# Two transformer layers on one core: who adds the last block's probability sums, and where the work around the end of attention stands

## The diff under test

In each pass, all eight additions of the last block are made by VectorE, the odd ones one step after their probabilities (capped at the last step). The four output products and the two pairs of norm chunks stand one step later, and the bias additions and GpSimd's inverse deviation are moved to suit. The total of the last but one pair is made in step 63, that of the last pair in step 65, behind the last values, not in the forward stage. ScalarE copies the totals out at the end of attention. VectorE inverts them after the first split of the forward stage, not before it.

```diff
--- before.py
+++ after.py
@@ -39,9 +39,9 @@
 L0_CHUNKS, L1_CHUNKS = 24, 21
 MAX_AT = (4, 6, 8, 10, 12, 14, 16, 18, 20, 22, 24, 26, 28, 30, 32)
 MAX_AT_K = (0, 2, 5, 7, 9, 11, 14, 16, 18, 20, 23, 25, 27, 29, 32)
-WO_AT = 52
-LN2_AT = 59
-BIAS_AT = (49, 49, 50, 51, 53, 54, 55, 56)
+WO_AT = 53
+LN2_AT = 60
+BIAS_AT = (49, 49, 50, 51, 53, 54, 56, 56)
 TURNS = ((("k", 1, 0), -1, 1, 5), (("k", 1, 1), 3, 3, 10), (("q", 0, 1), 11, 13, 29), (("q", 1, 1), 25, 27, 57))
 
 
@@ -79,11 +79,19 @@
 
 def totals_step(i, pair):
 
+    if pair >= SUMS // 2 - 2:
+        return STEPS - 1 if pair == SUMS // 2 - 2 else STEPS + 1
     return 2 * pair + (3 if layer(i) == 0 and pair < 2 else 4)
 
 
 def by_vector(m):
-    return m in (SUMS - 3, SUMS - 1)
+
+    return m >= SUMS - 8
+
+
+def vector_step(m):
+
+    return min(sum_unit(m) // 2 + m % 2, STEPS - 1)
 
 
 
@@ -749,7 +757,7 @@
                     for tt, at_ in enumerate(BIAS_AT):
                         if layer(i) == 0 and m == at_:
                             add_bias(i, tt)
-                    if m == 53:
+                    if m == 56:
                         deviation("ln2", i, 0)
                     if m >= 8 and m % 8 == NORM_AT:
                         normalise(i, m // 8 - 1)
@@ -1023,9 +1031,7 @@
                         some(maxima[3:] if fills else maxima[4:])
                     if LAG <= u < UNITS + LAG:
                         values(i, u - LAG)
-                    if s == STEPS + 1:
-                        totals(i, SUMS - 4)
-                    for pair in range(SUMS // 2 - 2):
+                    for pair in range(SUMS // 2):
                         if s == totals_step(i, pair):
                             totals(i, 2 * pair)
                     some(rows_at(i, s))
@@ -1052,8 +1058,6 @@
                                        [ring[:, j % RING, 1024 * l + P * c:1024 * l + P * c + P] for l in range(2)],
                                        [aT[:, l, c, half] for l in range(2)], c == 0, c == C - 1)
                         mm.then_inc(f1_mm.sem, 1)
-                    if n == 0:
-                        totals(i, SUMS - 2)
                     keys = narrow_forward(i, n)
                     some(keys[0:1] if spread(keys) else ())
                     if n >= 1:
@@ -1282,6 +1286,7 @@
                     if i == 3 and u == 92:
                         load_qkv()
                 o_copy(i, 7)
+                d_copy(i, 7)
 
             def narrow(key):
                 if key[0] in ("ln1", "ln2"):
@@ -1307,8 +1312,6 @@
                         act.dma_start(dst, src).then_inc(done, 16)
                     if i == 3 and n == 5:
                         load_wo()
-                    if n == 0:
-                        d_copy(i, 7)
                     if n < 2:
                         finish(i, 6 + n)
                     if j < NB:
@@ -1546,14 +1549,13 @@
                     if blk >= 1 and s % 8 == INVERT_AT:
                         invert(i, blk - 1)
                     for m in range(8 * blk, 8 * blk + 8):
-                        if by_vector(m) and sum_unit(m) // 2 == s:
+                        if by_vector(m) and vector_step(m) == s:
                             add_probs(i, m)
                     for q, (st, ch) in enumerate(here):
                         if s == st:
                             split_low(i, q, 0)
                         if s == st + 1:
                             split_low(i, q, 1)
-                invert_last(i)
                 if i == 3:
                     scales_1()
 
@@ -1600,6 +1602,8 @@
                         split(i, n)
                     else:
                         output(i, 1)
+                    if n == 0:
+                        invert_last(i)
                     if n == 4:
                         norm_apply("ln2", i, 1)
                     if j < NB:
```

## The program it belongs to

```python
h = ada_norm(x, cond)                       # layer 0; layer 1: ln(x) * (1 + sc1) + sh1
scores = einsum('bhqd,bhkd->bhqk', q, k) / sqrt(32)
attn = softmax(scores)                      # row maximum, exp, row total, inverse
out = einsum('bhqk,bhkd->bhqd', attn, v)
x = x + out @ wo (+ bo)                     # layer 1: x + g1 * (out @ wo.T)
h = ada_norm(x, cond)                       # ln2
x = x + gelu(h @ w1 + b1) @ w2 + b2         # layer 1: gated by g2
```

## Baseline

| what | value |
|---|---|
| time, median of 3 | 4036.52 us (4033.8 to 4041.73) |
| profiled execution: time, span | 4039.97 us, 4038.1 us |
| TensorE busy | 3800.2 us (94%) |
| VectorE busy | 2466.3 us (61%) |
| ScalarE busy | 1603.3 us (40%) |
| GpSimd busy | 1711.6 us (42%) |
| additions on GpSimd, L702, x496 | 1175.6 us, mean 2384 ns |
| chain that ended last: TensorE, VectorE, GpSimd | 80%, 9%, 4% of the span |
| granted TensorE clock, mean | 0.975 |

### Profiler output for the unedited kernel

How to read it: one execution, slowest core, us unless ns; L and a number is a source line. 1 busy time by engine, 2 the same in 40 slices (tenths; PEclk the granted TensorE clock), 3 DMA queues, 4 the chain that set the end, 5 groups by cost and what they waited for, 6 DMA issues and landing times.

```text
span 4038.1 us, 53506 instructions
## 1 busy us (share of the span) xinstructions
PE 3800.2 (94%) x20400; PEld 1502.4 (37%) x20400; DVE 2466.3 (61%) x3903; ACT 1603.3 (40%) x2807; POOL 1711.6 (42%) x955
## 2 busy tenths in 40 slices
PE   6988899998999989999899998999899998999999
PEld 4322344333543335433254323432244333533244
DVE  4687645765457755576555777367664776467742
ACT  1365312653125632155421653136511563136521
POOL 2376412673216742066510664037510673126620
PEclk9899999999999999999999999999999999999999
DMA  4232243212423223332233022311222112311122
GB/s 143 52 99 91 97 106 86 71 54 82 107 78 81 59 74 89 100 82 59 85 100 94 17 62 69 111 40 25 82 80 90 30 38 79 113 53 25 61 66 94
DMA packets 138973, 305.21 MB, mean 76 GB/s; under 512 B 19632, under 2 KB 59588, under 8 KB 137824
## 3 DMA queue, kind: packets, MB, share of 16 engines
q10 hardware_dynamic: 50944, 174.62, 13.4%
q1 hardware_dynamic: 87776, 127.17, 12.1%
HBM read 223.46 MB, written 36.66 MB: 64 GB/s over the span
## 4 chain that ended last, share of the span: by engine, by line
PE 80%; DVE 9%; POOL 4%; issue 3%; ACT 3%; DMA 1%; SPq 0%; ACTq 0%; POOLq 0%; DVEq 0%
PE ps L806 12%; PE ps L807 12%; PE ps L808 12%; PE ps L986 10%; PE ps L907 9%; PE ps L969 8%; PE ps L843 7%; PE ps L1001 5%; DVE mcol L1476 3%; PE ps L860 2%; POOL sums L702 2%; ACT probs L1157 2%; DVE ring L1526 2%; PE ps L824 1%; DVE dcopy L1493 1%
## 5 line engine op out<-in xcount | busy, mean ns | idle before, releaser
L702 POOL TENSOR_TENSOR sums<-probs 128x1024 f32<-128x1024 f32 x496 | 1175.6, 2384 | 1039.5 <-PE ps L1001 570.0
L1476 DVE TENSOR_REDUCE mcol<-ps 128x1 f32<-128x512 f32 x2048 | 1289.4, 682 | 454.0 <-PE ps L907 451.6
L1157 ACT ACTIVATE probs<-ps 128x512 f32<-128x512 f32 x2048 | 1098.9, 607 | 854.0 <-PE ps L969 617.6
L907 PE MATMUL ps<-ks,qs 97*128 97x512 f16 x2048 | 790.6, 388 | 64.4 <-DVE mcol L1476 47.0
L969 PE MATMUL ps<-qs,ks 98*128 98x512 f16 x2048 | 776.6, 389 | 77.4 <-ACT probs L1157 73.0
L1302 ACT ACTIVATE sums<-ps,cols 128x512 f32<-128x512 f32 x256 | 175.9, 687 | 1153.9 <-PE ps L808 1153.9
L986 PE MATMUL ps<-probs,v_sb 128*32 128x512 f32 x4096 | 568.0, 631 | 0.0
L907 PEld LDWEIGHTS ps<-ks,qs 97*128 97x128 f16 x2048 | 199.7, 98 | 624.9 <-DVE mcol L1476 375.2
L806 PE MATMUL ps<-ring,probs 128*128 128x512 f16 x1024 | 390.8, 382 | 20.6 <-DVE probs L1572 20.6
L806 PE MATMUL ps<-aT,ring 128*128 128x512 f16 x1024 | 388.3, 379 | 6.5 <-ACT dcopy L1169 6.5
L807 PE MATMUL ps<-ring,probs 128*128 128x512 f16 x1024 | 390.3, 381 | 0.0
(11 more groups left out here) (106 smaller groups left out, 3273.7 us busy)
## 6 DMA issues: line engine op xcount, KB each, us to landing
ring<-halves ACTq DMA_DIRECT2D x208, 512.0 KB, 3.4
qs<-hl SPq DMA_DIRECT2D x192, 128.0 KB, 4.0
ring<-halves SPq DMA_DIRECT2D x48, 512.0 KB, 6.4
ring<-in_weights ACTq DMA_DIRECT2D x39, 512.0 KB, 4.3
halves<-ring ACTq DMA_DIRECT2D x37, 512.0 KB, 2.9
ks<-hl SPq DMA_DIRECT2D x120, 128.0 KB, 4.4
dcopy<-inverses SPq DMA_DIRECT2D x56, 256.0 KB
probs<-in_x SPq DMA_DIRECT2D x8, 1024.0 KB, 6.9
```

Source lines behind the costliest of these rows:

```text
L702: pool.tensor_tensor(sums[:, m % SUM_SLOTS, :, :], prob(u - 2), prob(u), ALU.add).then_inc(sum_set[0].sem, 1)
L907: pe.matmul(bank, qs[0:K_MAX, hh, h, P * qt:P * qt + P], ks[0:K_MAX, key_set(i, hh), key_head(i, hh, h), 512 * half:512 * half + 512], sta ...
L1157: act.activation(prob(u)[:, e, :], ps[:, w % SCORE_BANKS, :], ACT.Exp).then_inc(exp_done.sem, 1)
L1476: dve.tensor_reduce(mcol[:, blk % 2, 4 * j + qt, half:half + 1], src, AX.X, ALU.max).then_inc(n_free[0], 1)
```

## Timing with the edit

New time over old: 0.9821, so faster.

The changed kernel takes 3963.81 us (median of 4 runs, 3959.56 to 3971.53) against 4036.36 us before on the same chips (4 runs, 4033.8 to 4041.73). The ratio is 0.9821, with a 95% interval of 0.9803 to 0.9839: faster by 72.6 us, 9.1 us in each of the eight passes. The profiled execution after the change took 3959.56 us.

A forecast was written before the change was run, and what follows sets the result against it. TensorE was taken to bound the kernel at 94% of the span. Gains of 3 to 4 us and 5 us, summed to 8 to 9 us in each of eight passes, took 4036.5 to 3968 us, range 3930 to 4010 us.

The forecast's parts named there:

- the last block: Start of each pass's last block: about 4 of 4.6 idle TensorE microseconds expected back, 3 to 4 us gained per pass.
- the hand-over: From attention to the forward stage: early totals and the split ahead of the inversion were to give 5 us per pass.
- 19 us of work: Last block: the change takes 19 us of additions away from GpSimd and gives VectorE 7 us more.
- some idling: Last block: additions stand behind VectorE's norm, which in layer 0 waits for GpSimd's two late bias additions; some idling is left.
- the inversion's 3.35 us: Hand-over: 3.35 us and most of the copy's wait leave the path; output products need the inversion some 10 us later.
- The slow clock: Hand-over: the split's first product started at half clock; about 1.5 us of slow clock were to go.

## Looking back

### Why the forecast came out right, and which of its steps did not

**The main cause.** Two causes of about the same size make most of the 72.6 us. One is the hand-over from attention to the forward stage: the last totals made before the forward stage, copied at the end of attention, and inverted behind the first split. With this part alone the kernel gained 33 us (ratio 0.9914). The other is the order on GpSimd at the end of attention. Before, GpSimd's program had the inverse deviation of the second norm ahead of the additions 54 and 55. It waited there for the variance, and the exponentials, which need those sums to free their slots, waited with it. So it stands in pass 5 (layer 1) of the kernel before, in the timelines of GpSimd and then of ScalarE:

```profile
2882.48 0.20 POOL L680 TENSOR_TENSOR sd<-mv,eps 128x4 f32<-128x4 f32 x1 [4.51 <-DVE mv L1364]
2883.75 2.35 POOL L702 TENSOR_TENSOR sums<-probs 128x1024 f32<-128x1024 f32 x1
```

```profile
2886.21 1.08 ACT L1157 ACTIVATE probs<-ps 128x512 f32<-128x512 f32 x2 [2.60 <-POOL sums L702]
```

In pass 1, of layer 0, where more of its own work stood in the way, GpSimd's wait was 1.84 us. Putting the deviation behind these two additions, and the norm chunks that need it one step later, gave 30 us on top of the hand-over (ratio 0.9914 to 0.9840), most of it in layer 1. The engine of the additions, which the change is named after, gave 12 us once the places were right (0.9850 to 0.9821, intervals that just touch) and nothing measurable without them (0.9914 to 0.9911).

**The sum.** The forecast was 8 to 9 us a pass and 3968 us. Measured were 9.1 us a pass and 3963.8 us, near the middle of the range. Its two terms were 3 to 4 us for the last block and 5 us for the hand-over; with the last block's part alone (the engine of the additions and all places) the kernel gained 5.1 us a pass, with the hand-over alone 4.2 us. The errors were of opposite sign and cancelled, which is luck.

**The last block: the step that failed.** The forecast said that the idle time comes back because VectorE adds in 1.22 us what takes GpSimd 2.38 us, and that 19 us of work leave GpSimd in each pass. It had seen that the additions queue behind the wait for the variance, and yet it priced the engine and not the order. The 19 us count eight additions, but VectorE made two of them before: six moved, and GpSimd's busy time fell by 14.1 us a pass (1711.6 to 1599.0 us over eight). With the additions on VectorE but the places as before, the kernel took 4001.6 us, against 4005.1 us without them (ratios 0.9911 and 0.9914). The additions that held the exponentials in that kernel were 54 and 55, the last of the block before, and they stay on GpSimd. In place of the engine stands the order: of the 5.1 us a pass that the last block gave, all the places together make 3.2 us (ratio 0.9914 to 0.9850), the order alone 3.7 us (0.9914 to 0.9840; the two do not differ beyond noise), and the engine 1.5 us.

**What the engine does give.** VectorE's norm is short where GpSimd has nothing to do beside it. Its four operations took 7.88 us in layer 0 and 8.95 us in layer 1 in the kernel before, and 2.77 us and 1.92 us in the changed one. With the additions on VectorE but the places as before they still took 7.88 and 6.92 us, with the additions 54 and 55 on GpSimd beside them. With the additions on GpSimd and only the order changed they took from 1.92 us (pass 0) to 7.8 us (passes 1 to 3). That they share something is what the Trainium skill, "SBUF — State Buffer", section "Who interferes with whom", states: `tensor_scalar` can enter a mode that takes the port pair which VectorE shares with GpSimd, and then one of the two waits for the whole instruction of the other. The trace agrees, with some 2 us for each operation, near the length of one GpSimd addition (2.36 us); no run here varied the mode. That the engine's 12 us come by way of the shorter norm is not shown.

**What was left idle.** The forecast expected some idling to stay in layer 0, behind GpSimd's two late bias additions. That held: in the changed kernel the norm starts 16.1 us after the last row maxima are written in layer 0 and 13.7 us in layer 1, and the two bias additions last 2.49 us. TensorE idles for 3.9 us of 16 in the stretch of pass 1 in which that norm starts.

**The hand-over: right in the whole, one of its parts not needed.** The forecast took the inversion's 3.35 us off the path by two means together, the early totals and the inversion's move behind the first split. With that one move undone the kernel took 3967.8 us (ratio 0.9825 against 0.9821), which is no difference that can be told from noise. With the early totals, copy, inversion and split run beside the two first products of the forward stage and end with them (from 944.77 to 949.8 us, 5 us in all). That does not make the early totals the only remedy. In the kernel before, the late totals themselves held TensorE for 0.81 us, and the split behind the inversion for 2.50 us; in the changed one the split's product follows without a wait:

```profile
960.51 0.38 PE L806 MATMUL ps<-aT,ring 128*128 128x512 f16 x1 [0.81 <-ACT dcopy L1169]
965.76 0.61 PE L806 MATMUL ps<-ring,probs 128*128 128x512 f16 x1 [2.50 <-DVE probs L1572]
```

ScalarE had the split's input ready at 959.44 there, and the split took 1.15 us in the changed kernel. An estimate from these rows is that the move alone would have ended it near 960.6, before the second product, and so have taken the 2.50 us away too. No run tried it. From the last values to the product of the first split it was 10.6 us before and 6.0 us after the whole change, and 6.3 us with the hand-over alone. The slow clock behind the wait went too, as forecast: the matmuls of the split's product followed each other by 0.43 us before and by 0.22 us after.

**What stays open.** The deviation's place and the norm chunks' place were moved together, so their 30 us are not divided between them; in pass 5 the wait ahead of GpSimd's addition 54 is gone, while TensorE's wait for the chunks stayed much as it was (2.11 us, then 2.24 us). The order was tried alone only with the deviation behind addition 55, not behind 56 as in the change. That the later places of the output products and bias additions are worth anything is not shown (ratio 0.9850 with them, 0.9840 without, additions on GpSimd in both). Nor is the whole change clearly faster than the hand-over with the order alone (0.9821 against 0.9840, intervals that overlap).

### What to carry to other kernels

On an engine that runs its program in order, look for a short operation that waits for another engine and has ready work behind it: here one such place cost some 30 us of 4036, and two numbers took them back, while a faster engine for later work of the same kind gave nothing as long as that place stayed. When a wait ends in a chain of copy, inversion and split, ask which input comes late; here, once it came early, the order inside the chain no longer mattered. Undo the parts of a change one at a time before crediting the one it is named after: here two terms that missed in opposite directions gave a sum that was right.

### What was not expected of the hardware

The addition of two 128x1024 f32 tiles took 1.225 us on VectorE in the kernel before (mean of 16) and 1.28 us in the changed one (mean of 64), and 2.38 us on GpSimd in both. The Trainium skill, "VectorE: DVE Perf Modes", section "The TRN2 errata", gives (N+151)/0.96 ns for an f32 `tensor_tensor`, an estimate of 1.224 us for N of 1024; the trace of the kernel before agrees.

What was not expected is how far a quiet GpSimd reaches. Three groups of VectorE's instructions in the changed kernel, the additions, the low parts of the norm chunks and the norm:

```profile
L1472 DVE TENSOR_TENSOR sums<-probs 128x1024 f32<-128x1024 f32 x64 | 81.1, 1280 | 18.7 <-PE ps L1009 15.5 <-ACT probs L1161 2.7
L1400 DVE TENSOR_TENSOR aT<-turn,aT 128x512 f16<-128x512 f32 x64 | 52.2, 816 | 2.2
L1377 DVE TENSOR_SCALAR v_sb<-ks,mv,rs 128x512 f32<-128x512 f32 x64 | 37.8, 655 | 40.4 <-POOL rs L690 40.4
```

In the kernel before the additions took 19.6 us on VectorE, the second group 66.3 us (mean 1035 ns) and the norm 86.4 us (mean 1410 ns). VectorE took on 61.5 us of additions, and the two other groups gave 14.1 and 48.6 us back, so that its busy time as a whole fell by 2.1 us. Pass 1 of the kernel before shows the effect on the second group side by side: one of its operations, started at 937.17 while GpSimd was adding (935.88 to 938.23), took 1.61 us, and the next, with GpSimd idle, 0.69 us.
